# Scores and weighted sums in pairs in one attention, two norms moved into the blocks beside them, and one layer's FFN projection in one block

## What was changed

In layer 0's attention TensorE's steps go in pairs: the scores of two steps, the weighted sums of two, then the two pieces of other work. The pieces have new places (tokens of batch b+2 are turned at the end of turn b, queries before keys), and VectorE's, GpSimd's and ScalarE's programs are put in the order that goes with it; the residual is made ahead and then copied by one more GpSimd operation for each batch. The last turn also takes the norm of the first FFN chunk and the split of W1. In layer 0's FFN the norm for layer 1 is made a chunk behind the experts (statistics, apply, transposes, copy, largest value), and the two scales come at its end; the sum over image rows is taken by the activation that writes them. The block of the norm is gone, as are the three blocks of scales. The f1 block takes 512 tokens at a time in six PSUM banks of one feature tile each, adds the part of the mean image as a second matmul with a broadcast operand where a bias for each batch was, and holds the chains of both scales. The diff, cut to its core:

```diff
+            def next_residual(b):
+                wait(e, m.residual_ready, b)
+                e.tensor_tensor(residual_next[:, :, :], qp[:, :, :], bcast(g.l0_bo[:, :].unsqueeze(1), [P, TPB, D]),
+                                ALU.add).then_inc(m.residual_next_ready, 1)
...
+            def split_w1(first, end):
+                f = g.l0_first
+                e.wait_ge(g.weights_loaded, 16 * len(g.loads))
+                for x in range(first, end):
+                    e.tensor_copy(f.w1_hi[:, x, :], g.l0_w1[:, x, :]).then_inc(m.w1_hi_ready, 1)
+                    e.wait_ge(m.w1_hi_ready, x + 1)
+                    e.tensor_tensor(f.w1_lo[:, x, :], g.l0_w1[:, x, :], f.w1_hi[:, x, :], ALU.subtract).then_inc(m.w1_lo_ready, 1)
...
+            def first_statistics():
+                f = g.l0_first
+                CT = f.TILES
+                e.wait_ge(m.x_updated, 3 * (CT // TPB))
+                for t in range(CT):
+                    e.bn_stats(f.stats[:, t, :], g.x[:, t, :]).then_inc(m.first_stats, 1)
+                e.wait_ge(m.first_stats, CT)
+                for t in range(CT):
+                    e.bn_aggr(f.mv[:, t, :], f.stats[:, t, :]).then_inc(m.first_stats, 1)
+                e.wait_ge(m.first_stats, 2 * CT)
+                e.tensor_scalar(f.var[:, 0:CT], f.mv[:, :, 1], 1.0 + EPS, EPS * EPS, ALU.mult, ALU.add).then_inc(m.first_var_ready, 1)
+                e.tensor_scalar(f.var[:, CT:2 * CT], f.mv[:, :, 1], EPS, None, ALU.add).then_inc(m.first_var_ready, 1)
+                e.tensor_scalar(f.neg_mean[:, :], f.mv[:, :, 0], -1.0, None, ALU.mult).then_inc(m.first_var_ready, 1)
+
+            def first_apply():
+                f = g.l0_first
+                e.wait_ge(m.first_rstd_ready, 1)
+                for t in range(f.TILES):
+                    e.tensor_scalar(f.z[:, t, :], g.x[:, t, :], f.mv[:, t, 0:1], f.rstd[:, t:t + 1], ALU.subtract,
+                                    ALU.mult).then_inc(m.first_z_ready, 1)
...
-                for n in range(STEPS):
-                    if n + 1 < STEPS:
-                        scores(b, n + 1)
-                    elif after:
-                        scores(b + 1, 0)
-                    if n > 0 or before:
-                        weighted(b, n - 1)
...
+                _, after, _ = parts(b)
+                last_item[:] = [("z", b + 1, 0) if after else ("q_turned", b, 1), ("k_turned", b, 3)]
+                for n in range(1, STEPS, 2):
+                    for k in (n + 1, n + 2):
+                        if k < STEPS:
+                            scores(b, k)
+                        elif after:
+                            scores(b + 1, k - STEPS)
+                    weighted(b, n - 1)
+                    weighted(b, n)
+                    between(b, n)
+                    between(b, n + 1)
...
+            def next_statistics(c):
+                e.wait_ge(m.x_updated, c + 1)
+                for t in range(CT):
+                    steps.add(e.bn_stats(next_stats[:, t, :], g.x[:, CT * c + t, :]))
+                steps.settle()
+                wait(e, m.next_z_ready, CT * c)
+                for t in range(CT):
+                    steps.add(e.bn_aggr(next_mv[:, t, :], next_stats[:, t, :]))
+                steps.settle()
+                wait(e, m.next_rstd_ready, c)
+                e.tensor_scalar(next_var[:, :], next_mv[:, :, 1], EPS, None, ALU.add).then_inc(m.next_var_ready, 1)
+
+            def next_apply(c):
+                e.wait_ge(m.next_rstd_ready, c + 1)
+                wait(e, m.aux_filled, aux_filled(c - 1, "next") if c else 0)
+                for t in range(CT):
+                    e.tensor_scalar(next_z[:, t, :], g.x[:, CT * c + t, :], next_mv[:, t, 0:1], next_rstd[:, t:t + 1], ALU.subtract,
+                                    ALU.mult).then_inc(m.next_z_ready, 1)
+
+            def next_top(c):
+                e.wait_ge(m.next_zT_ready, c + 1)
+                e.tensor_reduce(l1.top[:, B + c:B + c + 1], l1.zT[:, c * CW:(c + 1) * CW], AX.X, ALU.max, apply_absolute_value=True
+                                ).then_inc(m.next_top_ready, 1)
+
...
+            next_statistics(CHUNKS - 1)
             img_top(B - 1)
-            e.wait_ge(m.top_ready, 3 * B)
+            e.wait_ge(m.top_ready, 2 * B)
+            largest_part(2, l1.img_top[:, :])
+            next_apply(CHUNKS - 1)
+            next_top(CHUNKS - 1)
+            e.wait_ge(m.next_top_ready, CHUNKS)
+            largest_part(3, l1.top[:, B:B + CHUNKS])
+            largest_last()
+            keep_last_scales()
...
-        with ExitStack() as ctx:
-            s = Scope(nc, ctx, "l1a_norm")
-            front = AllTiles(s, g)
-            turn = [s.ps(f"turn{n}") for n in range(front.BANKS)]
-            m = s.sems(["z_kept", "top_ready"])
...
-        activation_scales(nc, g, "l1s_in", [l1.img_top[:, :], top[:, 0:AllTiles.BANKS]], [scales(IMG), scales(Z)])
-        activation_scales(nc, g, "l1s_fused", [top[:, 0:B + 1]], [scales(FUSED)])
-        activation_scales(nc, g, "l1s_hid", [top[:, 0:B]], [scales(HID)])
...
-                    for p in range(U):
-                        for k in range(FT):
-                            wait(e, m.h_ready, U * u + p + 1)
-                            e.activation(hid[:, k, bass.ds((U * u + p) * T, T)], hps[p][:, k * T:(k + 1) * T], ACT.Relu,
-                                         scale=sc[:, :], bias=f1_bias[:, k, bass.ds(U * u + p, 1)]).then_inc(m.h_kept, 1)
...
+                def keep_h(c, k):
+                    e.wait_ge(m.h_ready, FT * c + k + 1)
+                    e.activation(hid[:, k, c * S:(c + 1) * S], hps[(FT * c + k) % BANKS][:, :], ACT.Relu, scale=sc[:, :],
+                                 bias=g.l1_bf1[:, k:k + 1]).then_inc(m.h_kept, 1)
...
+                def hidden(c, k):
+                    n = FT * c + k
+                    wait(e, m.h_kept, n - BANKS + 1)
+                    features = slice(k * P, (k + 1) * P)
+                    out = hps[n % BANKS][:, :]
+                    e.matmul(out, q["f1"][:, 0, features], qx[c % 2][:, :], start=True, stop=False)
+                    e.wait_ge(m.avg_quantised, 1)
+                    e.matmul(out, q["f1"][:, 1, features], bcast(qa[:, PER * c:PER * (c + 1)].unsqueeze(2), [P, PER, T]),
+                             start=False, stop=True).then_inc(m.h_ready, 1)
...
+                largest_part(0, top[:, 0:B + 1])
+                largest(0)
+                keep_scale(0, FUSED)
+                e.tensor_tensor(sc[:, :], step[:, FUSED:FUSED + 1], w("f1"), ALU.mult).then_inc(m.out_scale_ready, 1)
+                quantise(0)
                 e.wait_ge(m.avg_shifted, 1)
                 e.tensor_scalar(qa[:, :], shift_a[:, :], MAGIC, None, ALU.subtract).then_inc(m.avg_quantised, 1)
-                e.wait_ge(m.avg_projected, 1)
-                e.wait_ge(m.scale_ready, 1)
-                for k in range(FT):
-                    e.tensor_scalar(f1_bias[:, k, :], aps[:, k * B:(k + 1) * B], sc[:, :], g.l1_bf1[:, k:k + 1], ALU.mult,
-                                    ALU.add).then_inc(m.bias_ready, 1)
```

More of the change, by code:

```diff
@@ new lines, in between @@
+            def between(b, n):
+                before, after, after_that = parts(b)
+                if n == STEPS:
+                    if after_that:
+                        tokens(n, b + 2)
+                    return
+                if before and n == 1:
+                    turn_pv(n, b - 1, 3)
+                if after and n == 2:
+                    queries(n, b + 1)
+                if before and n == 3:
+                    turn_o(n, b - 1)
+                if after and n == 4:
+                    keys(n, b + 1)
+                if before and n == 5:
+                    output(n, b - 1)
+                if n in (6, 9, 13):
+                    turn_pv(n, b, (6, 9, 13).index(n))
+                if after and n == 7:
+                    values(n, b + 1)
+                if after and n in (8, 11, 12, 15):
+                    turn_keys(n, b + 1, (8, 11, 12, 15).index(n))
+                if after and n in (10, 14):
+                    turn_queries(n, b + 1, (10, 14).index(n))
@@ L978, in turn @@
             def turn(b):
-                before, after, _ = parts(b)
+                before, after, after_that = parts(b)
                 for n in range(STEPS):
                     if n == 0 and before:
[L982 to L987, removed]
+                        keep_kS(b, 3, 1)
+                    if n == 1 and before:
+                        keep_pv(b - 1, 3)
                     if n == 2 and before:
@@ L990, in turn @@
                     if n == 3 and after:
-                        norm(b + 1)
-                        k_high(b + 1)
[L993 to L997, removed]
+                        keep_q(b + 1, 0)
+                    if n == 3 and not after:
+                        first_statistics()
+                    if n == 8 and not after:
+                        first_apply()
```

(122 more changed lines are left out.)

402 lines of the change are left out of this document (191 added, 211 removed).

## The computation

```python
x = x + _L0_xattn_ref(_layernorm(x), ctx, ctx, ...)   # 16 heads of 8; q and k l2-normalised per token;
                                                      # softmax(q k) v, @ Wo, + q projection, layernorm
x = x + _L0_ffn_ref(_layernorm(x), ...)               # 8 experts, top 2 by a router, W1 128x256, gelu, W2 256x128
x = x + _L1_xattn_ref(_layernorm(x), ctx, ...)

def bitnet_linear(x, W, b):                            # every projection of _L1_xattn_ref
    w_scale = jnp.maximum(jnp.mean(jnp.abs(W)), 1e-05)
    qW = jnp.sign(W) * (jnp.abs(W) > 0.5 * w_scale)
    i_scale = jnp.maximum(jnp.max(jnp.abs(x)), 1e-08) / 127.0   # one maximum over the whole tensor
    qx = jnp.clip(jnp.round(x / i_scale), -128.0, 127.0)
    return jnp.einsum('...i,oi->...o', qx, qW) * (w_scale * i_scale) + b

avg_img = jnp.mean(image_embeds, axis=1, keepdims=True)
concatenated = jnp.concatenate([fused, jnp.broadcast_to(avg_img, (b, s, e))], axis=-1)
h = jax.nn.relu(bitnet_linear(concatenated, W_f1, b_f1))        # 256 -> 512
return bitnet_linear(h, W_f2, b_f2)                             # 512 -> 128
```

## The kernel as it stood

| | before |
|---|---|
| median of 3 runs | 1656.27 us (1655.55 to 1656.34) |
| the profiled execution, its own time | 1655.02 us |
| its span | 1653.2 us |
| PE / DVE / ACT / POOL busy, of the span | 87% / 60% / 57% / 39% |
| PE / ACT / POOL busy in 100 to 150 us (layer 0's attention), of 50 us | 48.01 / 37.14 / 23.66 us |
| last matmul of layer 0's attention starts | 250.51 us |
| layer 0's FFN, 320 to 400 us: PE / DVE / ACT busy, of 80 us | 71.90 / 55.06 / 57.89 us |
| mean granted TensorE clock, 500 to 560 us | 0.74 |

### Its profile

One profiled execution on the slowest core, in us unless ns is written; L12 is line 12 of the kernel. 1 busy time (PEld: TensorE's weight loads), 2 busy tenths in 40 slices (PEclk: granted clock), 3 DMA queues, 4 the chain that ended last, 5 costly groups with the idle time before them and its releaser, 6 DMA issues. The chain is left out here.

```text
span 1653.2 us, 30254 instructions
## 1 busy us (share of the span) xinstructions
PE 1430.5 (87%) x9781; PEld 1013.6 (61%) x9791; DVE 986.8 (60%) x2435; ACT 938.7 (57%) x1928; POOL 650.0 (39%) x685
## 2 busy tenths in 40 slices
PE   2999996996776366999999879789999999999995
PEld 2444445985454255776777556567777777777764
DVE  3566645757665545676666446466666666666651
ACT  1577784774564534666665433256666656666652
POOL 3254434000000052656655412246456456465541
PEclk8799997998898577999999989889999999999998
DMA  4300000000000041000000000000000000000002
GB/s 133 90 1 0 0 1 26 1 1 1 1 0 1 2 116 33 1 1 0 0 0 1 1 1 1 1 0 2 1 1 0 0 0 0 0 0 0 1 2 77
DMA packets 29766, 20.47 MB, mean 12 GB/s; under 512 B 9489, under 2 KB 26744, under 8 KB 29688
## 3 DMA queue, kind: packets, MB, share of 16 engines
q1 hardware_dynamic: 28536, 18.95, 4.1%
q10 hardware_dynamic: 1152, 0.52, 0.1%
HBM read 18.42 MB, written 1.05 MB: 12 GB/s over the span
## 5 line engine op out<-in xcount | busy, mean ns | idle before, releaser
L1833 POOL TENSOR_TENSOR l3a_prob<-l3a_prob,l3a_rinv 128x512 f32<-128x512 f32 x256 | 260.4, 1040 | 199.8 <-DVE l3a_rinv L2061 196.5
L1993 ACT ACTIVATE l3a_prob<-l3a_scores_ps,l3a_nmax 128x512 f32<-128x512 f32 x256 | 173.3, 683 | 134.2 <-DVE l3a_nmax L2055 134.2
L2055 DVE TENSOR_REDUCE l3a_nmax<-l3a_scores_ps 128x2 f32<-128x1024 f32 x128 | 150.8, 1219 | 83.2 <-PE l3a_scores_ps L1879 83.1
L853 ACT ACTIVATE l0a_prob<-l0a_scores_ps,l0a_k_scale 128x1024 f32<-128x1024 f32 x128 | 141.6, 1114 | 53.0 <-PE l0a_scores_ps L759 52.9
L1833 POOL TENSOR_TENSOR l2a_prob<-l2a_prob,l2a_rinv 128x512 f32<-128x512 f32 x128 | 130.0, 1040 | 88.3 <-DVE l2a_rinv L2061 87.9
L1892 PE MATMUL l3a_turned_ps<-const,l3a_prob 128*128 128x128 f32 x1024 | 156.2, 275 | 3.3 <-DVE l3a_probT L2067 1.2
L1892 PEld LDWEIGHTS l3a_turned_ps<-const,l3a_prob 128*128 128x128 f32 x1024 | 118.2, 141 | 27.2 <-DVE l3a_probT L2067 11.9
L1993 ACT ACTIVATE l2a_prob<-l2a_scores_ps,l2a_nmax 128x512 f32<-128x512 f32 x128 | 86.8, 684 | 70.7 <-DVE l2a_nmax L2055 70.7
L1903 PE MATMUL l3a_work_ps<-l3a_probT,l3a_v 128*64 128x256 f32 x1024 | 124.7, 385 | 1.6 <-ACT l3a_probT L2000 0.9
L2067 DVE COPY l3a_probT<-l3a_turned_ps 128x512 f32<-128x512 f32 x128 | 87.8, 686 | 51.4 <-PE l3a_turned_ps L1892 51.4
L1903 PEld LDWEIGHTS l3a_work_ps<-l3a_probT,l3a_v 128*64 128x64 f32 x1024 | 68.3, 136 | 51.8 <-issue 23.6
(11 more groups left out here) (623 smaller groups left out, 3601.7 us busy)
## 6 DMA issues: line engine op xcount, KB each, us to landing
l1f_w<-in_L_ffn_w SPq DMA_DIRECT2D x16, 256.0 KB, 2.8
load_ctx_rows<-in_ctx SPq DMA_DIRECT2D x1, 1536.0 KB, 7.5
l3f_experts_w<-in_L_ffn_W SPq DMA_DIRECT2D x24, 64.0 KB, 1.9
w_l_w<-in_L_ffn_W SPq DMA_DIRECT2D x1, 1024.0 KB
out_x<-x_tokens SPq DMA_DIRECT2D x8, 128.0 KB, 1.9
const<-in_constants SPq DMA_DIRECT2D x1, 589.0 KB
w_l_wo<-in_L_xattn_Wo SPq DMA_DIRECT2D x1, 512.0 KB
l0f_raw_f<-in_L_xattn_W_f SPq DMA_DIRECT2D x1, 512.0 KB, 4.1
```

The costliest lines, as they stand in the source:

```text
L853: e.activation(prob[n % 4][:, :], sc[n % 2][:, :], ACT.Exp, scale=kscale[:, n % KT:n % KT + 1]).then_inc(m.prob_ready, 1)
L1833: e.tensor_tensor(prob[n][:, :], prob[n][:, :], bcast(rinv[:, n:n + 1], [P, S]), ALU.mult).then_inc(m.prob_ready, 1)
L1993: e.activation(prob[at][:, :], bank(u), ACT.Exp, bias=nmax[:, at:at + 1], accum_out=rsum[:, at:at + 1]).then_inc(m.exp_ready, 1)
L2055: e.tensor_reduce(nmax[:, at:at + 2], sps[:, i * 1024:(i + 1) * 1024].rearrange("p (h k) -> p h k", h=2), AX.X, ALU.max, negate=True).then ...
```

## Measured

Run time went down by 2.3%.

The kernel after the change takes 1617.2 us (median of 4 runs, 1615.91 to 1617.46) against 1655.91 us for the kernel before (median of 4 runs, 1655.35 to 1656.34): the ratio is 0.9765, with a 95% interval of 0.9748 to 0.9782, so 2.35% faster. The profiled execution took 1615.91 us, its span is 1614.0 us (before 1653.2), the mean granted TensorE clock 0.942 of full speed (before 0.933).

The account below looks back on a forecast made before the run. TensorE was taken to set the pace in layer 0's attention, with the other gains where TensorE idles. 18 + 6 + 7 + 12 - 2 = 41 us gave 1615, taken as 1618 us for bank waits, between 1603 and 1635.

Parts of the forecast that it names:

- The sum: Whole kernel: savings of 18 + 6 + 7 + 12 less a cost of 2 make 41 us, or 1615 us.
- Pairs: Layer 0's attention: fewer changes of tile shape save TensorE 0.28 us for each of 64 pairs, 18 us.
- First chunk's norm: Gap of 12.45 us between layer 0's attention and FFN: statistics, powers and apply leave it, 6 us saved.
- Layer 1's norm: After layer 0's last token update: only the last chunk's quarter stays, one block end goes; 7 of 17 us saved.
- 2 us of cost between the experts: Layer 0's FFN: work put between the experts, mostly VectorE's, costs perhaps 2 us.
- f1: Layer 1's f1 and scales: 16 ReLUs at most about 0.95 us each, plus 7 us, make 22 of 34.3; 12 saved.
- The 3 us kept back for waits on the shared banks: Whole kernel: 1618 us taken instead of 1615, as the tight order loses something to waits for two shared PSUM banks.
- The way to the slower side: Layer 0's attention: waits for exponentials and banks, 0.7 us a pair, cost 45 us, ending at 1661; chance of slower 0.03.

## Afterwards

### Why the prediction was right, and where it was not

Predicted were 1618 us (1603 to 1635); measured 1617.2. The main cause of the outcome is that TensorE does its work of layer 0's attention in pairs: with single steps in the same places the kernel took 1642.4 us, 25.2 us more. Against the kernel before the pairs bring less than that, since the new places without them make a turn 0.7 us longer (26.2 against 25.5). The new f1 block (layer 1's projection to 512 features) is second: with the old one put back it took 1632.4 us, 15.2 more. The sum was nearly exact, but one of its steps failed, others were mis-sized, and one gain came unasked.

- **Pairs, forecast 18 us.** The mechanism was right: TensorE set the pace, and it pays at each change of tile shape. It was taken as 0.28 us a pair, 2.2 us a turn; the turn went from 25.5 to 22.8 us, 2.8 saved. That did not reach the end whole: 14.2 us were saved over five steady turns, but the first output projection came 1.3 us later than before, and the last part took 2.5 us more, because of the next point. The attention ended 10.3 us earlier, and some 16 would be left with the wait of the next point taken out.

  Count the changes of work in a turn of 16 steps: single steps, each of scores, a weighted sum and one other piece, have 48; with only the other work in twos it is 40, and TensorE's own work takes 1.15 us less; with scores and sums in twos as well it is 24, and another 2.2 us go. That is 0.14 us for each change. In total time the first half brought more (15.7 us, and 9.5 for the second), because of waits: the other work standing together also took away 1.1 us a turn of waiting for VectorE, and the pairs of scores and sums brought 1.0 us of waiting back. Why those waits went is not shown, and no run keeps the tile shapes while changing, for instance, only the data types. The Trainium skill, TensorEngine Tiling (Array Packing), section Key Properties, has it that a change of tiling mode drains TensorE; the traces fit it: one step's scores take 0.43 us until the next work starts and two steps' 0.66, one weighted sum 0.57 and two 1.00.
- **First chunk's norm, forecast 6 us: the step that failed.** The forecast was that its statistics, powers and apply leave the gap between the attention and the FFN. They did, and the gap shrank by 5.9 us. What was missed is what they do where they go. The apply stands in VectorE's queue ahead of a copy that TensorE needs, and waits for GpSimd's power, which stands behind the batch's update; TensorE idles 5.07 us and then runs for some time at its lower clock. With that apply six steps later the attention ended 4.9 us earlier, counted from the same scores, and the kernel took 1608.3 us, 8.9 less. With the norm at the end of the block the gap grew back by 4.8 us and the attention ended 6.0 us earlier, and the median was 1612.0 (runs from 1608.4 to 1616.3). So the move as made is worth nothing or less (-1.2 us in the traces), and 3 to 4 us with the apply six steps later (3.2 in the traces, 3.7 by the medians, though the single runs of the two overlap). The Trainium skill, TensorE: Matmul & The Clock Gate, section Architectural detail, says that VectorE's queue is strictly in order; the trace agrees: the copy starts at 230.18 us behind the apply of 228.51, though VectorE had stood idle for 4.05 us before that apply.
- **Layer 1's norm, forecast 7 us and 2 us of cost between the experts.** Between the traces the stretch from the last token update to layer 1's first work went from 17.8 to 10.8 us, so 7.0 measured. The FFN that now holds three quarters of that norm grew by 0.9 us; TensorE is busy 102 of 105 us there both before and after, and took the added transposes almost unseen. No run puts this norm back alone.
- **f1, forecast 12 us.** 14.4 us between the traces, 15.2 when undone. The term was mis-sized: a ReLU of 512 columns was put at up to 0.95 us behind a slow TensorE, 15.2 us for 16. From the first to the end of the last it was 12.7 us (509.01 to 521.71), two shifts of 0.8 included; chains and start took the 7 us forecast. (The old block's 32 ReLUs of 256 columns took 15.0 us, with waits of 1.8 to 1.9 us for TensorE ahead of three of their four groups.) The first four ReLUs, behind TensorE at its lower clock, took 3.28 us; from 513.8 us on TensorE had its full clock (a matmul of 512 columns then takes 0.38 us instead of 0.63), and the last eight ran back to back in 5.46.
- **Not forecast: 2.4 us in code that is the same.** 0.9 us fall before the experts of layer 1's FFN, where eight matmuls of 128 columns behind the norm took 1.05 us instead of 1.68, so TensorE reached its full clock sooner. 1.2 us fall in layer 2's attention, at a granted clock of 0.98 instead of 0.97; there the executions with single steps and with the old f1 took 286.4 and 286.3 us as in the kernel before and the one with the later apply 285.0, so this part comes and goes with no change to that code.
- **The 3 us kept back for waits on the shared banks** were not needed. The wait of 1.15 us a turn is one for VectorE's copy of a weighted sum, not for a bank; the bank wait of 1.00 us a turn that the kernel before had is gone, and 0.27 us behind the value projection stands in its place.
- **The way to the slower side** needed 0.7 us of new waiting a pair. It exists in small: two of the eight pairs of scores take 0.82 and 0.97 us instead of 0.66, 0.06 us a pair on average. Its 45 us on top of the sum's 1615 would be 1660 us, not 1661.

So the total was right partly by luck. The attention brought 7.7 us less than forecast; f1 brought 2.4 more, the work between the experts cost 1.1 less, 2.4 came from code that did not change, and the 3 us kept back were not used.

### What to carry to other kernels

Where TensorE sets the pace with small matmuls of changing shape, count the changes, not only the columns: here each cost about 0.14 us. Do two steps of one kind in a row, and put the odd pieces together too; then read which waits the new order takes away or brings, as those came here to half as much as the changes, or to as much. Work moved off a gap into a busy block has to be followed in the queue it enters: ask what stands behind each of its waits, since VectorE here passed GpSimd's delay on to TensorE. When two traces are compared at one event, take the same earlier event in both as the zero: here 1.1 us of a difference of 6.0 were there before the changed code ran. One stage's term may be judged by undoing it alone; terms of this size hide one another in a total.

### What the runs showed of the hardware

- The weight loads of the second of two score steps run during the matmuls of the first: in the kernel after, the pair's four loads stand in one row of 0.30 us, and its first matmuls last 0.50. Two steps then cost 0.66 us instead of 0.86.
- An idle stretch of 5.07 us within a turn cost 6.0 us by the end of the attention (16.0 us from the same scores to the last matmul with it, 10.1 without it), since behind it 16 matmuls took 1.77 us instead of 1.07. With only the apply moved six steps the median fell by 8.9 us, where the traces show 4.9; the rest was not traced to a place. The profiled execution was slower than the other three, whose mean granted clock was 0.943 to 0.944 against 0.939 to 0.940 in the three unprofiled runs of the kernel after.
- ScalarE writes a ReLU of 512 columns from PSUM in 0.68 us (eight in 5.46) and one of 256 in 0.47 (eight in 3.75): half the columns cost about two thirds of the time.
- One kernel, with its norm at the end of the block, spread over 8 us from run to run (1608.4 to 1616.3), where the others stayed within 5. The time goes with TensorE's mean granted clock: 0.939 in the slowest of its runs, 0.947 in the two fastest. What makes the clock differ from run to run was not found.
